# The order of small work inside the attention steps of a gated cross-attention and expert kernel

## What was changed

On VectorE, the second part of the routing choice (`choose`) comes after the fourth maximum, the first residual and the fourth reciprocal; positions and one-hots come after the low parts of the probabilities. On GpSimd, the scales of the second half of the rows come after two of the four probability tiles and not after all four. On TensorE, the rank products come after the fourth attention product and not before it. No instruction is added or removed.

```diff
@@ -637,22 +637,22 @@
                 inverse(b + 1, 1)
                 if not first:
                     compare(b - 1)
-                    choose(b - 1)
                 inverse(b + 1, 2)
                 top(b + 1, 3)
                 residual(b, 0)
                 inverse(b + 1, 3)
+                if not first:
+                    choose(b - 1)
                 residual(b, 1)
-                if not first:
-                    positions(b - 1)
-                    row_hots()
-                    col_hots(b - 1)
                 if first:
                     norm2(b, 0)
                     norm2(b, 1)
                 for j in range(KN):
                     probsT_low(b + 1, j)
                 if not first:
+                    positions(b - 1)
+                    row_hots()
+                    col_hots(b - 1)
                     norm2(b, 0)
                 residual(b, 2)
                 if not first:
@@ -1044,9 +1044,12 @@
                 if last:
                     gather(1, 1, rows, True)
                 else:
-                    for i in range(T):
+                    for i in range(2):
                         normalise_probs(b + 1, i)
                 scales1(b, 1)
+                if not last:
+                    for i in range(2, T):
+                        normalise_probs(b + 1, i)
                 for h in range(2):
                     if not last:
                         xT_low(b + 1, 2 * h)
@@ -1266,9 +1269,9 @@
                 energies(b + 1, 3, first)
                 attend(b, 1)
                 attend(b, 2)
+                attend(b, 3)
                 if not first:
                     ranks(b - 1)
-                attend(b, 3)
                 transpose_probs(b + 1)
                 attend(b + 1, 0)
                 if not first:
```

## The computation

```python
query = einsum('bnc,dc->bnd', ctx, Wq) + bq          # ctx (4, 512, 256), Wq (128, 256)
key = einsum('bnc,dc->bnd', ctx, Wk) + bk
attention = softmax(einsum('bnd,bmd->bnm', query, key), axis=-1)
x = x + tanh(g_xattn) * einsum('bln,bmn->blm', layernorm(x), attention)   # x (4, 512, 512)

h = layernorm(x).reshape(-1, 512)
routing_weights = sigmoid(h @ Wg.T)                  # 8 experts
_, top = top_k(routing_weights + bias, 2)
expert_w = the two chosen weights, divided by their sum, zero elsewhere
g = silu(h @ W1[e].T) * (h @ W3[e].T) * expert_w[e]  # F = 256
x = x + tanh(g_ffn) * sum over e of g @ W2[e].T
```

## Baseline

| | before |
|---|---|
| median of 3 runs | 355.28 us (354.39 to 357.76) |
| profiled execution, its own time | 354.79 us |
| its span | 353.0 us |
| TensorE matmul busy | 323.3 us (92%) |
| VectorE busy | 191.5 us (54%) |
| ScalarE busy | 149.3 us (42%) |
| GpSimd busy | 175.4 us (50%) |
| TensorE busy from 79 to 111 us | 29.70 of 32.00 us, granted clock 0.95 |
| VectorE busy from 79 to 111 us | 25.38 of 32.00 us |
| TensorE busy from 127 to 353 us (experts) | 214.04 of 226.00 us, granted clock 0.98 |

### Its profile

One profiled execution on the slowest core, in us unless ns is written; L12 is line 12 of the kernel. 1 busy time (PEld: TensorE's weight loads), 2 busy tenths in 40 slices (PEclk: granted clock), 3 DMA queues, 4 the chain that ended last, 5 costly groups with the idle time before them and its releaser, 6 DMA issues.

```text
span 353.0 us, 5513 instructions
## 1 busy us (share of the span) xinstructions
PE 323.3 (92%) x1566; PEld 236.0 (67%) x1566; DVE 191.5 (54%) x500; ACT 149.3 (42%) x266; POOL 175.4 (50%) x212
## 2 busy tenths in 40 slices
PE   3779999979979989999998998999999999999991
PEld 1264867856768845576775766777877778777860
DVE  2358556996699457776489357343244334433330
ACT  1664675256454355655482452232323232323220
POOL 2626773475277361744453436544644554455323
PEclk9989999989998969999999999999999999999996
DMA  6999647507952834275355463664766556655544
GB/s 196 394 412 427 269 146 278 234 0 210 407 220 63 263 133 142 45 170 90 62 100 110 65 119 62 120 98 83 123 119 100 101 106 118 102 99 104 88 59 59
DMA packets 22156, 53.82 MB, mean 152 GB/s; under 512 B 3856, under 2 KB 3888, under 8 KB 21232
## 3 DMA queue, kind: packets, MB, share of 16 engines
q0 software_dynamic: 8800, 20.64, 33.0%
q1 hardware_dynamic: 13328, 32.83, 25.3%
HBM read 33.74 MB, written 19.73 MB: 151 GB/s over the span
## 4 chain that ended last, share of the span: by engine, by line
PE 68%; DVE 12%; DMA 6%; issue 4%; ACT 4%; POOL 3%; SPq 1%; POOLq 1%; DVEq 1%; ACTq 0%
PE ps_e L1333 30%; PE ps_a L1358 6%; PE ps_a L1353 5%; PE ps_t L1237 4%; PE ps_a L1229 4%; PE ps_a L1361 4%; PE ps_e L1147 3%; PE ps_e L1343 2%; DMA rows_sb<-x_rows 2%; DMA xT_sb<-x_cols 2%; PE ps_a L1363 2%; PE ps_e L1229 2%; PE ps_e L1158 1%; DMA xn_dram<-rows_sb 1%; DVE hots L555 1%
## 5 line engine op out<-in xcount | busy, mean ns | idle before, releaser
L1094 POOL DMA_INDIRECT out<-plain_ops,slot_tok x39 | 64.2, 1645 | 85.1 <-ACT plain_ops L942 48.0
L690 DVE SCALAR_TENSOR_TENSOR plain_ops<-plain_ops,probs_xg,ps_e 128x256 f32<-128x256 f32 x39 | 18.7, 479 | 80.4 <-ACT plain_ops L936 78.5
L1078 POOL DMA_INDIRECT probs_xg<-xn_dram,slot_tok x39 | 41.2, 1057 | 24.0 <-issue 11.9
L936 ACT ACTIVATE plain_ops<-ps_e 128x256 f32<-128x256 f32 x39 | 14.9, 383 | 84.9 <-PE ps_e L1333 84.9
L942 ACT COPY plain_ops<-ps_a 128x512 f32<-128x512 f32 x39 | 22.9, 586 | 42.3 <-PE ps_a L1363 28.7
L1333 PE MATMUL ps_e<-w,split_ops 128*128 x137 | 38.2, 395 | 0.0
L1333 PE MATMUL ps_e<-w_hi,split_ops 128*128 x78 | 36.8, 480 | 0.0
L1333 PE MATMUL ps_e<-split_ops 128*128 x136 | 35.3, 338 | 0.0
L1229 PE MATMUL ps_a<-split_ops 128*128 128x512 f32 x96 | 29.7, 456 | 4.7 <-ACT split_ops L807 4.7
L1333 PEld LDWEIGHTS ps_e<-split_ops 128*128 128x128 f32 x136 | 25.7, 189 | 5.6 <-issue 1.2
L1358 PE MATMUL ps_a<-w,plain_ops 128*128 x52 | 26.8, 596 | 2.2 <-DVE before L702 2.2
(11 more groups left out here) (175 smaller groups left out, 650.8 us busy)
## 6 DMA issues: line engine op xcount, KB each, us to landing
w<-w SPq DMA_DIRECT2D x5, 2048.0 KB, 13.6
rows_sb<-x_rows SPq DMA_DIRECT2D x8, 512.0 KB, 4.8
xT_sb<-x_cols SPq DMA_DIRECT2D x4, 1024.0 KB, 7.7
out<-rows_sb SPq DMA_DIRECT2D x8, 512.0 KB, 3.0
xn_dram<-rows_sb SPq DMA_DIRECT2D x8, 512.0 KB, 5.1
plain_ops<-ctx_cols SPq DMA_DIRECT2D x4, 512.0 KB, 7.6
w<-w SPq DMA_DIRECT2D x2, 1024.0 KB, 10.1
probs_xg<-xn_dram,slot_tok POOLq DMA_INDIRECT x39, 4.2
```

What stands on the lines that cost most here:

```text
L1078: nc.gpsimd.indirect_dma_start(xg[:, buf, :], None, xn_dram[0:rows, :], bass.IndirectOffsetOnAxis(ap=slot_tok[:, j:j + 1], axis=0)).then_i ...
L1094: nc.gpsimd.indirect_dma_start(out[0:rows, :], bass.IndirectOffsetOnAxis(ap=slot_tok[:, j:j + 1], axis=0), y_sb[:, par, :], None, compute_ ...
```

## A guess before measuring

TensorE looked like the bound in the attention steps, but VectorE's later second normalisation was taken to set the end. Lags of 2.3 us in batch 1 and 2.7 in batch 2, together 5.0 us, gave 360.2 us, range 356.8 to 362.5.

## Measured

Change in run time: +1.5%.

The changed kernel took 358.24 us (median of 20 runs, 355.87 to 361.41), the kernel before 353.34 us in the 20 runs beside it (351.58 to 357.76). The ratio is 1.0147, with a 95% interval of 1.0122 to 1.0173: the change costs 4.9 us. The change's profiled execution took 358.13 us, that of before 354.79 us, so the two traces differ by less (spans 356.3 and 353.0) than the medians. Some executions are slow ones, at a lower granted clock; the medians include them and the ratios leave them out.

What follows compares the result with a forecast made beforehand.

Steps and rivals of the forecast that it cites:

- What the change removes: Attention steps of batches 1 and 2: scales, fourth maximum and low parts come early, the product ending about 4 us sooner.
- late low parts: Attention product of batch 2: it takes 4.78 us because the low parts of the probabilities arrive late.
- The series of low parts and run: VectorE, batch 2: low parts end at 104.1, the run behind them at 110.9, second normalisation 2.7 us later.
- the run of 6.8 us: VectorE, batch 2: ranks to one-hots is an unbroken run from 99.02 to 105.80, 6.8 us.
- the low parts of 2.4 us: VectorE, batch 2: four low parts take 2.4 us, and can now start at about 101.7 and end at 104.1.
- the 2 us that the forecast had named: VectorE before the low parts: some 2 us of idling, since the run no longer fills that gap.
- the sum of 5.0 us: Both full attention steps: the second normalisation's lag is kept in each, together 5.0 us.
- 2.3 us in batch 1 and 2.7 in batch 2: Estimated lag of VectorE's second normalisation in each attention step, on the path that sets the end.
- the expert stage moving as a whole: Expert stage behind the attention steps: it only shifts later with the lag, together 5.0 us.
- The path into the experts: Last step: GpSimd waits 4.54 us for the stored normalised rows before the first gather, so the normalisation's lag is kept.
- The other side, 351 us: Attention steps: unseen slack in one-hots and normalisation lets the kernel take 351 us; faster by over 1% had chance 0.06.
- TensorE's removed wait of 2.2 us: TensorE ahead of the attention product: it stands 2.20 us; on the other side its removal counts in both steps.

## Looking back

### Why the prediction was right

The forecast was 360.2 us with a range of 356.8 to 362.5, and slower by over 1% with a chance of 0.72. Measured: 358.24 us, 1.47% slower. The forecast added 5.0 us to the 355.28 us of three runs; in 20 runs the kernel before took 353.34 us, so the measured addition is 4.9 us.

**The main cause, as the runs show it:** in the changed kernel VectorE is on the path through each of the two full attention steps, and the change makes its stretch there, from the statistics of the second half's rows to the second normalisation, 2.3 us longer each time: 20.59 us instead of 18.29 in batch 1, 20.58 instead of 18.28 in batch 2. These 4.6 us are the larger part of the 6.2 us by which the first expert product comes later (133.17 against 126.97 us). Another 1.3 us lie between the steps (14.70 against 13.43), where TensorE works at half clock, and 0.4 us behind the last. That the stretch is on the path was tried by making its column one-hots twice: 2.03 and 2.05 us more in the two steps, and the time rose from 1.0147 to 1.0266 of the kernel before (364.95 us by the median).

**What the change removes: right.** The forecast said that scales, fourth maximum and low parts come early and that the attention product ends about 4 us sooner within its step. The product waited no longer and took 3.43 us. It ended 15.95 us after the step's second-half statistics, against 20.03 us before (74.09 - 58.14, 78.22 - 58.19): 4.1 us sooner. The reason given for the old length does not hold, though. The forecast put the 4.78 us of batch 2 down to late low parts; the trace shows no wait for them within the product, TensorE busy throughout and a granted clock of 0.50 from 105.2 to 108.2 us, behind a wait of 2.20 us. The same twelve products took 3.41 us at 1.00 in the changed kernel.

**The series of low parts and run: right in sum, wrong in the parts.** The forecast took the run of 6.8 us and the low parts of 2.4 us as fixed, and put the run behind. In batch 1 the second normalisation was to come 2.3 us later and came 2.25 us later (78.73 against 76.48). The low parts began 12.1 us after batch 2's second-half statistics, where the forecast's times give 11.8. The run was shorter, though, 6.08 us in batch 1: its column one-hots no longer share their time with GpSimd's low parts of x and take 2.13 us instead of 4.06. The choice of the experts has taken that collision over: its mask of 128x32 took 1.26 us instead of 0.17. With GpSimd held back until the mask was ready the choice was quick again, but VectorE's wait for the transposes grew from 0.90 to 2.02 us, the 2 us that the forecast had named, and the stretch fell only 0.5 us. So the wait for the end of the attention product and its transposes, which the one-hots used to fill, is the floor, as forecast; the collision fills most of it. In batch 2 the run took 6.0 us where 6.8 were forecast and began 0.4 us later than forecast, so VectorE's stretch grew by 2.3 us and not 2.7.

**The term that was mis-sized: the sum of 5.0 us, of which "2.3 us in batch 1 and 2.7 in batch 2", with the expert stage moving as a whole.** Batch 2 added 2.3 us by itself. The forecast had no term for TensorE's clock. After a wait of 4.78 us the granted clock was 0.51 from 79 to 84.5 us, the table products took 1.97 us and not 1.01, the four projections 3.75 and not 1.96, and the next step began 1.3 us later than VectorE's lag explains. With 16 spare products in that wait the clock stayed at 1.00 and the span between the steps fell to 13.15 us. The kernel before kept 1.00 in its table products and projections too; it had its half clock earlier in the step, in the attention product. The Trainium skill, page "TensorE: Matmul & The Clock Gate", section "What's actually happening", says of the gate that "the default state is throttled, and activity releases the throttle"; the trace agrees: 1.00 while TensorE is busy up to 74 us, 0.51 on the first work behind the wait, and 1.00 again from 84.5 us on.

**The path into the experts: only in part.** The forecast had the second normalisation set the end by its stored rows, for which GpSimd waits ahead of the first gather. GpSimd's wait is still there (4.55 us against 4.54) and the gather came 5.84 us later, but the profile's chain of the work that ended last, which runs over that gather in the kernel before, stays on TensorE in the changed one: 24 products behind the table product take 6.84 us there, at a granted clock of 0.50 up to 118 us, against 5.69 before.

**The expert stage did not move as a whole.** In the traces it took 226.0 us before (126.97 to 353.0) and 223.1 after (133.17 to 356.3), because in the kernel before the half clock fell on the first expert products (5.46 us for six of them against 2.84). That is why the two profiled executions differ by 3.3 us where the first expert product differs by 6.2. The medians, 4.9 us apart, lie between, and the forecast of 5.0 us came out by this offset as much as by its own terms. That part of the agreement is luck.

**The other side, 351 us, did not come.** It had TensorE's removed wait of 2.2 us count in both steps, and rested on slack behind the one-hots. The changed kernel has none: with the column one-hots made twice VectorE's stretch grew by all of it in both steps, and the time by 4.2 us by the ratios.

**What the parts cost by themselves.** No single part can be called the one at fault. Each alone was slower than the kernel before: the one-hots moved down alone 364.11 us, the ranks moved down alone 362.69 us (1.0211), the scales moved up alone 1.0088 of before. GpSimd's and TensorE's parts together with VectorE's order of before took 361.61 us, and the changed kernel with its one-hots moved back up 361.80 us: VectorE waits 0.91 us for the ranks in the first of them, and in both its column one-hots stand beside GpSimd's low parts of x and take 4.05 and 4.16 us instead of 2.13. TensorE then waits 4.34 and 3.71 us for the low parts within the attention product. In every order that was tried the four projections of batch 1 took 3.45 to 3.76 us, except in the kernel before and in the one whose wait was filled with spare products (1.96 us in both), and the span between the steps was 14.67 to 15.68 us against 13.43 and 13.15. Of all the orders that were run the kernel before has the shortest stretch on VectorE, 18.3 us against 19.8 to 22.6. What stays open is why some of these orders, whose first expert product comes at the same time as in the changed kernel (133.51 and 133.54 against 133.17 us), take 3.5 us more by the median. The traced executions do not have that difference: they took 358.52 and 358.74 us, against 358.13 us of the changed kernel's. Of the other eight executions of these two kernels seven took 361.47 to 363.73 us at a granted clock of 0.953 to 0.958, lower than in any run of the changed kernel (0.960 to 0.978). That points to more time at half clock, and no trace shows where.

### What to carry to other kernels

When TensorE waits in a stage, ask which engine carries the path through the whole stage before the wait is taken away: here VectorE needed longer than TensorE, so ending TensorE's wait of 2.53 us early left it one of 4.78 us later in the step, and the half clock behind it fell on the table products and projections instead of the attention product. Work of an engine on the path belongs into that engine's own waits; moved behind what the wait was for, it stands in series. And when work moves, its neighbour in time moves too: look at what it will run beside, on VectorE and GpSimd above all.

### What the hardware showed that was not expected

Small VectorE instructions beside a GpSimd subtraction over 128x512 elements (two of them take 2.5 to 2.7 us) took as long as one of those: the mask 1264 to 1271 ns against 173, an addition on 128x8 elements 1.31 us against 0.17, a copy 1.34 against 0.23. Reductions beside it did not grow: the order of the experts took 0.42 us in both kernels. The Trainium skill, page "SBUF — State Buffer", section "Who interferes with whom", says that VectorE in a two-port mode and GpSimd exclude each other for a whole instruction and that a VectorE instruction with two inputs in SBUF contends with a GpSimd instruction that reads it, while a reduction does not contend. The rows of the addition and of the reduction agree; for the mask and the copy, which read one input, they agree if these ran in a two-port mode, which no row shows.

The time of the changed kernel follows its mean granted clock closely: the eleven runs with 0.973 to 0.978 took 355.87 to 358.34 us, the nine with 0.960 to 0.967 took 359.53 to 361.41 us. Filling one wait of TensorE held the clock there (1.00 from 74 to 84.5 us), and then the clock fell later (0.62 from 124 to 133 us, where the changed kernel had 1.00), with no gain in the median (359.64 us).
